# Other steps for the weight units, the masked queries first in GpSimd's step, one reciprocal quarter later in VectorE's

### What does this kernel compute?

```python
x = x + xattn(layernorm(x), ctx)       # q,k,v projections, scores + bias, softmax, @ wo
h = layernorm(x) * gamma + beta
keys, values = h @ Wk.T + bk, h @ Wv.T + bv
w = exp((keys @ Wka.T + bka) / 16)
x = x + cumsum(w / cumsum(w) * keys) * values          # along the 32 tokens
x = x + sum_e gate_e * ((silu(x @ w1[e]) * (x @ w3[e])) @ w2[e])   # top 2 of 8, sparse mixer gates
```

### What was edited?

Units start with step 8 instead of step 1. They take every step but those in which GpSimd, one step later, would issue the first, second or third scatter of a group; before, they took three steps of every four. In GpSimd's step the masked queries come ahead of the copy of the last column and of the low context part. Of the two reciprocal quarters in VectorE's step K_INV + 1, the second goes behind the keys' low part and the reciprocal of the sums.

```diff
+U_FIRST = 8
...
+UNIT_STEPS = [n for n in range(U_FIRST, B + 1) if (n + 1 - END[0]) % 16 not in (12, 13, 14)][:UNITS]
+
+
 def units_at(n):
 
-    return [3 * ((n - 1) // 4) + (n - 1) % 4] if 0 < n <= B and (n - 1) % 4 < 3 else []
+    return [UNIT_STEPS.index(n)] if n in UNIT_STEPS else []
...
             for n in range(STEPS):
+                if n + 1 < B:
+                    masked_q(n + 1)
                 if 0 < n <= B:
                     keep_last(n - 1)
                 if n + 2 < B:
                     low_ctx(n + 2)
-                if n + 1 < B:
-                    masked_q(n + 1)
                 for w in units_at(n - 1):
                     low_unit(w)
...
                 for c in due(n, K_INV + 1):
                     invert_weights(c, 1, 2, True)
-                    invert_weights(c, 2, 3, False)
                 for c in due(n, K_INV + 2):
                     invert_weights(c, 3, 4, True)
...
                 if n < B:
                     invert_sums(n)
+                for c in due(n, K_INV + 1):
+                    invert_weights(c, 2, 3, False)
```

### What did one profiled run look like?

One profiled execution on the slowest core, in us unless ns is written; L12 is line 12 of the kernel. 1 busy time (PEld: TensorE's weight loads), 2 busy tenths in 40 slices (PEclk: granted clock), 3 DMA queues, 4 the chain that ended last, 5 costly groups with the idle time before them and its releaser, 6 DMA issues.

```text
span 1793.0 us, 44576 instructions
## 1 busy us (share of the span) xinstructions
PE 1651.3 (92%) x12685; PEld 1452.9 (81%) x12686; DVE 1079.2 (60%) x3093; ACT 898.0 (50%) x2199; POOL 967.0 (54%) x1570
## 2 busy tenths in 40 slices
PE   6799999989999999999899755999999999999997
PEld 5689878878788788788787644888888888888886
DVE  4476687886887877967867665443433433334443
ACT  3577767767677667677666421222222222222222
POOL 3578678697797796886977642222222222222222
PEclk8899999999999999999999867999999999999999
DMA  4545345444354353453453345133334252433110
GB/s 136 172 148 156 113 119 144 124 140 142 117 156 125 107 167 107 131 156 109 144 140 108 102 186 198 42 118 105 101 118 145 78 179 80 139 109 112 37 42 11
DMA packets 129250, 217.93 MB, mean 122 GB/s; under 512 B 19352, under 2 KB 82382, under 8 KB 125008
## 3 DMA queue, kind: packets, MB, share of 16 engines
q1 hardware_dynamic: 114032, 139.77, 26.5%
q0 software_dynamic: 14496, 75.81, 12.1%
q10 hardware_dynamic: 576, 0.54, 0.1%
HBM read 664.24 MB, written 74.28 MB: 412 GB/s over the span
## 4 chain that ended last, share of the span: by engine, by line
PE 51%; POOL 22%; issue 12%; DMA 6%; DVE 5%; SPq 2%; POOLq 0%; ACT 0%; DVEq 0%; ACTq 0%
PE p L97 19%; PE py L97 10%; POOL ctxT_lo L408 5%; PE pk L97 4%; PE pv L97 3%; PE phT L1412 3%; POOL qbd_hi L418 3%; POOL qbd_f L418 3%; PE ppt L582 3%; POOL unit_lo L476 3%; POOL qbd_lo L425 2%; POOL xs_scratch L483 2%; PE psc L557 2%; PE ppt L571 2%; PE psc L599 2%
## 5 line engine op out<-in xcount | busy, mean ns | idle before, releaser
L97 PE MATMUL p<-wbuf,xT_hi 128*128 x1136 | 367.2, 404 | 1.0 <-DVE xT_lo L1580 1.0
L807 ACT ACTIVATE pr<-scores_biased,nmax 128x257 f32<-128x257 f32 x512 | 254.7, 500 | 120.5 <-DVE nmax L989 120.5
L408 POOL TENSOR_TENSOR ctxT_lo<-ctxT_all,ctxT_hi 128x512 fp32r<-128x512 f32 x128 | 165.9, 1296 | 191.9 <-ACT ctxT_hi L792 191.6
L97 PEld LDWEIGHTS p<-wbuf,xT_hi 128*128 128x128 f32 x1136 | 204.9, 190 | 39.3 <-issue 1.4
L1373 POOL DMA_INDIRECT ysb<-out_x,owner x71 | 72.9, 1026 | 294.8 <-issue 187.8
L97 PE MATMUL p<-wbuf,xT_lo 128*128 x568 | 223.6, 394 | 0.0
L1597 DVE TENSOR_TENSOR h<-g,p 128x512 f32<-128x512 f32 x142 | 97.7, 688 | 201.7 <-PE p L97 200.3
L989 DVE CUSTOM_DVE_ANT_0 scores_biased<-psc,negbias_all 128x257 f32<-128x257 f32 x512 | 188.2, 423 | 48.9 <-PE psc L557 29.4
L97 PE MATMUL py<-wbuf,hT_hi 128*128 x1136 | 211.9, 285 | 6.0 <-DVE hT_lo L1584 6.0
L97 PEld LDWEIGHTS py<-wbuf,hT_hi 128*128 128x128 f32 x1136 | 187.3, 192 | 18.7 <-issue 8.1
L1378 POOL DMA_INDIRECT out_x<-ysb,owner x71 | 72.6, 1023 | 220.6 <-DVE ysb L1590 219.7
(11 more groups left out here) (244 smaller groups left out, 4200.0 us busy)
## 6 DMA issues: line engine op xcount, KB each, us to landing
wbuf<-split_weights POOLq DMA_DIRECT2D x71, 6144.0 KB
wbuf<-split_weights POOLq DMA_DIRECT2D x79, 1536.0 KB
ctxT_all<-in_ctxT SPq DMA_DIRECT2D x128, 256.0 KB, 2.8
unit_raw<-in_w SPq DMA_DIRECT2D x96, 256.0 KB, 3.1
split_weights<-unit_hi SPq DMA_DIRECT2D x96, 256.0 KB
split_weights<-unit_lo SPq DMA_DIRECT2D x96, 256.0 KB
xt<-xs_scratch SPq DMA_DIRECT2D x71, 132.5 KB, 2.4
stat_spread<-stat_scratch SPq DMA_DIRECT2D x56, 128.0 KB, 4.8
```

The costliest lines, as they stand in the source:

```text
L97: mm = pe.matmul(out, stationary[a], moving[b], start=(first and i == 0), stop=(last and i == len(EXACT) - 1))
L408: pool.tensor_tensor(ctxT[1][:, n % 2], raw[:, n % RING], ctxT[0][:, n % 2].bitcast(F32), ALU.subtract).then_inc(s_cl, 1)
L807: act.activation(pr[:, n % 2, g, :], sc[:, g, :], ACT.Exp, bias=nmax[:, n % 2, g:g + 1], scale=-1.0, accum_out=rsum[:, n % 2, g:g + 1]).th ...
```

### How fast was the old version?

| | |
|---|---|
| median of 3 runs | 1794.69 us (1793.33 to 1798.7) |
| profiled execution, its own time; its span | 1794.71 us; 1793.0 us |
| busy: TensorE, VectorE, ScalarE, GpSimd | 1651.3, 1079.2, 898.0, 967.0 us |
| TensorE busy of 100 us: from 50, 150, 350, 450, 850 us | 91.11, 98.37, 91.68, 94.33, 89.05 us |
| 16 weighing matmuls at 57.36 us, at 65.92 us | 1.98, 1.09 us |
| VectorE's reciprocal of 256 columns, 28 times | 1736 ns each |
| GpSimd's scatter, one issue, mean in 400 to 500 us | 1159 ns |

### What was expected?

The prediction took TensorE as nearest to full through the 128 attention steps, its idle time being what can be won. Its terms, 12 + 1.5 + 11 + 1 = 25.5 us, gave 1769 us, range 1757 to 1782 us.

### Faster or slower?

The kernel needs nearly the same time, 0.39% less.

The changed kernel takes 1790.56 us (median of 13 runs, 1786.0 to 1795.04), the kernel before 1796.43 us beside it: a ratio of 0.9961, 95% interval 0.9949 to 0.9973. It is faster by about 6 us, not by the 25.5 us that the prediction had summed up.

A forecast was written before the change was run, and what follows sets the result against it.

The forecast's parts named there:

- The first unit at step 8: At the start, TensorE's 12.8 us stall behind ScalarE's prT copy goes: 12 us, plus 1.5 us for slower work after it.
- The change removes no work; it moves it between steps and within them.: Premise for the 128 attention steps: work is only moved, and what can be won is TensorE's idle time; no own size.
- Masked queries at the head and three of four scatter steps without a unit: In GpSimd's steps, masked queries ahead of ctxT_lo and fewer units in scatter steps cut the scores' qbd_lo waits: 11 us.
- the discount: Of the scores' 19.2 us of waits for qbd_lo only 11 counted, as VectorE's kT is nearly as late in the rest.
- The terms add up: Over the whole kernel, the gains at the start, on GpSimd and on VectorE sum: 12 + 1.5 + 11 + 1 = 25.5 us.
- The reciprocal quarter: On VectorE, the moved quarter (1.7 us) cuts the scores' waits for kT, mostly in routing and pooling steps: 1 us.
- The way to end slower: On GpSimd, ctxT_lo becomes the last wait by 1 us in some 40 loaded steps: about 1809 us; chance of slower 0.04.

### Why was the prediction wrong?

The main cause is a load that comes late. A unit is a piece of the expert weights that SyncE loads, ScalarE casts, GpSimd subtracts and SyncE stores. With the new unit steps, one unit load in every full group of 16 steps is issued by SyncE behind the spread of the pooling's statistics and is wanted a step later. ScalarE waits for it with the copy of prT (the turned softmax) behind, and TensorE, which needs that copy to weigh the values, stands seven times for 27.2 us, and for 2.2 us more in two shorter waits a step earlier, then runs at a lower clock (behind the stall read, 4.3 us at 0.50; the 16 weighing matmuls took 1.97 us there, 1.09 us a step later). With the step without a unit put behind the spread, the rest of the change kept, these 29.4 us of waits fell to 1.8 us and the kernel took 1755.2 us, against 1790.6 us for the change and 1796.4 us before. The 35.3 us are more than the 27.6 us of waits that went. The two traces show what else went: from the fourth step's scores to the last step's TensorE was busy 886.3 us instead of 899.0 us with the same matmuls, so it also ran faster. That run also spared ScalarE and GpSimd a unit in the step behind the spread; what this is worth was not measured by itself. With the same unit steps, and only SyncE's unit store and load put ahead of the statistics, the waits for prT went as well and the kernel took 1776.6 us.

- *The first unit at step 8 saves the stall at the start, 13.5 us.* Right: the weighing's wait of 12.8 us is gone, and the fourth step's scores start 14.0 us earlier (51.0 against 65.0 us). No context load took its place. With the unit steps of before and the rest of the change, the stall was back, 12.5 us.
- *"The change removes no work; it moves it between steps and within them."* True, and the step that failed follows from it: the sum looked at the moved units only on GpSimd, as 1.29 us less in a scatter step, and at ScalarE only in the first step. It put the units' way through SyncE at nothing, where the load of one unit waits for the store of the one two before it, in a program that also issues the statistics. The gap of one step in four had always fallen on the unit behind the spread; thirteen unit steps in a row put a load there that is wanted a step later. The unit steps alone made the kernel slower, 1802.1 us, although its fourth step's scores start 13.0 us earlier than before.
- *Masked queries at the head and three of four scatter steps without a unit are worth 11 of the 19.2 us of waits for qbd_lo (their low part), since kT (the low part of the keys) is nearly as late.* Right in mechanism, mis-sized. The masked queries alone on the kernel before gave 23.9 us (1772.9 us). The waits for qbd_lo fell from 19.2 to 3.4 us and those for kT fell too, over all steps from 29.4 to 24.2 us, where the discount had assumed that kT would hold the scores instead. Why kT came no later was not tried. The count of the units was off as well: the third scatter step of a group had no unit before, so two steps lost one (in the trace of before, GpSimd's scatters at 478, 490 and 505 us share their step with a unit; the one at 496 us does not).
- *The terms add up.* They do not. The unit steps alone had already taken the waits for qbd_lo to 0.6 us. Of the 19.2 us before, 9.1 us stood behind GpSimd's join of the spread statistics, in the step where the late load now stalls TensorE anyway, and 10.1 us in steps with scatters or the pooling's products, of which some lost a unit; which of the two took them away no run shows. On top of the unit steps the masked queries and the quarter brought 11.5 us (1802.1 to 1790.6 us), on the unit steps of before 24 us.
- *The reciprocal quarter, 1 us.* Nothing that these runs can tell: 1772.5 us with it, 1772.9 us without it, both with the masked queries first and the unit steps of before.
- *The way to end slower, ctxT_lo pushed behind the masked queries.* It did not happen: no wait for ctxT_lo is in TensorE's list, and the masked queries first were a plain gain. The loss was on an engine that the list of rivals left out.

The clock: the stretch behind the stall was granted 0.50, the one well ahead of it 1.00; in the wait itself the clock was 1.00 up to 400.0 us, with TensorE idle from 398.2 us on, and 0.50 from there. The Trainium skill, TensorE: Matmul & The Clock Gate, section "Part 1: The HAM clock gate", names two states, 1.2 and 2.4 GHz. The trace agrees: the 0.82 of 397.0 to 401.7 us is the mean over this change from the one to the other.

The late load took 6.7 us from issue to use, against a median of 3.4 us to land for the unit loads after the change; the DMA engines were busy 0.98 of 385 to 397 us, with the spread, the store of x and the unit's stores ahead of it. The Trainium skill, DMA: Bandwidth & Descriptors, section "Queues, rings and completion order", says that each engine consumes descriptors in ring order. The trace agrees in so far as the load behind these landed late. For this load the late issue (3.5 us from the unit's low part to its store) and the slow landing (3.3 us more than the median) weigh about the same; no run separates them.

### What carries over to other kernels?

When work is moved to other steps, follow each piece through every engine that touches it, the one that issues its loads above all: with two buffers, the load for the next use stands behind whatever that engine does in the step between. A regular gap can be slack that something irregular lives on, and the place of the gap matters more than the number of gaps: here the same number of free steps in each group, one of them moved, was worth 35 us. Parts of a change that end different waits of the same engine are best measured alone, since a part that stalls it hides what the other part is worth.

### What did the runs show that was not expected?

The stalls cost more than their waits: with the late loads gone, TensorE idled 23.1 us less and was busy 12.7 us less with the same matmuls, from the fourth step's scores to the last step's.

With the masked queries first and nothing else changed, the waits of the scores for qbd_lo and kT fell by 21.0 us over all steps, and the idle time of the weight loads ahead of the scores by 22.7 us, where the two profiled executions are 20.7 us apart. The sum of these waits was thus a fair measure of what the order cost here, where the prediction had counted 11 us.

Issuing takes time on SyncE as work does on another engine: eight issues of the spread took 3.69 us of a step of 7.7 us on average. With a unit's two stores and a load put ahead of them, GpSimd waited 30.8 us for the spread over the run, against 9.1 us in the changed kernel; SyncE's own wait for the unit that it stores may be a part of that.
